# A second cross attention's stacked keys: whole keys on VectorE, masked copies on ScalarE, no cleared buffers

## What was changed

VectorE makes the whole keys of each of the four groups in one operation of 128 x 512, straight from the projection, and ScalarE writes the 16 masked copies: twelve behind the silus of c, four behind the query evictions of e. GpSimd has no part in the keys. The third projection moves ahead of c, the numbers of filler matmuls change, and TensorE waits for each stack where it uses it.

```diff
-        KEY_BANKS = (5, 4, 6, 5)
+        KEY_BANKS = (5, 4, 6, 6)
 # GpSimd
-            pool.wait_ge(loaded["ew"], 16)
-            nc.gpsimd.tensor_tensor(bqs_e[:, :], col("ew", "bq"), col("ew", "selq").broadcast_to([P, GY]),
-                                    ALU.mult).then_inc(S["e_kprep"], 1)
...
-            for g in range(2):
-                pool.wait_ge(S["e_kh"], g + 1)
-                po.did(nc.gpsimd.tensor_scalar(KH[g][:, :], KH[g][:, :], col("ew", "selk"), None, ALU.mult))
-                po.wait()
-                whole = KW[:, g * M:(g + 1) * M]
-                nc.gpsimd.tensor_tensor(whole, KH[g][:, :], whole, ALU.add).then_inc(S["e_kprep"], 1)
...
-            for k in range(2 * JY):
-                nc.gpsimd.memset(KS23[:, k * M:(k + 1) * M].bitcast(f32), 0.0).then_inc(S["e_kprep"], 1)
 # TensorE
+                        if L == "c":
+                            pe.wait_ge(S["e_kprep"], 2)
...
+                    if L == "c" and q == 1:
+                        pe.wait_ge(S["e_kprep"], 4)
+                    if L == "c" and q == 0:
+                        pe.wait_ge(S["e_kprep"], 3)
...
-                keep_clock({"c": 2, "f": 6}[L], {"c": 6, "f": 12}[L])
+                keep_clock({"c": 2, "f": 6}[L], {"c": 3, "f": 12}[L])
...
             e_keys(1)
+            pe.wait_ge(S["norm_var"], nth(LAYERS, "c"))
+            e_keys(2)
...
             pe.wait_ge(S["c_yd"], adds_before(C_INNER, E0 - 2))
-            e_keys(2)
-            pe.wait_ge(S["c_done"], NT)
             e_keys(3)
-            keep_clock(3, 3)
+            keep_clock(3, 7)
...
-            pe.wait_ge(S["e_ks"], HY)
+            pe.wait_ge(S["e_kprep"], 1 + GY)
...
+                pe.wait_ge(S["e_ks"], k + 1)
 # ScalarE
+                    if L == "c" and q < 2 * (GY - 1):
+                        for k in (2 * q, 2 * q + 1):
+                            e_head_keys(k)
...
+            def e_head_keys(k):
+                g, j = k // JY, k % JY
+                act.wait_ge(S["e_kprep"], g + 2)
+                A(keys(k), KW[:, g * M:(g + 1) * M], ACT.Copy, scale=col("ew", "heads", j, j + 1)).then_inc(S["e_ks"], 1)
...
+            for k in range(JY * (GY - 1), HY):
+                e_head_keys(k)
 # VectorE
-            def e_keys(k):
...
-                    V.tensor_scalar(keys(k), KW[:, g * M:(g + 1) * M], col("ew", "heads", j, j + 1), None,
-                                    ALU.mult).then_inc(S["e_ks"], 1)
...
-                    V.scalar_tensor_tensor(out=keys(k, rows=rows), in0=KH[g % 2][rows, :],
-                                           scalar=col("ew", "selk", rows=rows), in1=pb(KEY_BANKS[g], rows=rows),
-                                           op0=ALU.mult, op1=ALU.add).then_inc(S["e_ks"], 1)
+            def e_whole_keys(g):
+                dve.wait_ge(S["e_kh"], g + 1)
+                V.scalar_tensor_tensor(out=KW[:, g * M:(g + 1) * M], in0=KH[g % 2][:, :], scalar=col("ew", "selk"),
+                                       in1=pb(KEY_BANKS[g]), op0=ALU.mult, op1=ALU.add).then_inc(S["e_kprep"], 1)
```

More of the change, by code:

```diff
@@ L1073, in experts @@
                 if L == "c":
-                    e_high_keys(1)
+                    e_high_keys(2)
                 if L == "f":
@@ L1098, in e_high_keys @@
                 if g >= 2:
[L1099 to L1103, removed]
+                    act.wait_ge(S["e_kprep"], g)
+                A(KH[g % 2][:, :].bitcast(f32r), pb(KEY_BANKS[g]), ACT.Copy).then_inc(S["e_kh"], 1)
+            def e_head_keys(k):
+                g, j = k // JY, k % JY
+                act.wait_ge(S["e_kprep"], g + 2)
+                A(keys(k), KW[:, g * M:(g + 1) * M], ACT.Copy, scale=col("ew", "heads", j, j + 1)).then_inc(S["e_ks"], 1)
             e_high_keys(0)
+            e_high_keys(1)
             experts("c", C_INNER)
@@ L1110, in _ @@
             act.wait_ge(loaded["dw"], 16)
-            e_high_keys(2)
+            e_high_keys(3)
             normalise("d")
@@ L1115, in _ @@
             A(XF[:, :], pb(7, 0, N), ACT.Copy).then_inc(S["d_xf"], 1)
-            e_high_keys(3)
             act.wait_ge(S["d_q"], 1)
@@ L1372, in _, with experts @@
             b_add(1)
-            def e_keys(k):
[L1376 to L1381, removed]
-                    V.tensor_scalar(keys(k), KW[:, g * M:(g + 1) * M], col("ew", "heads", j, j + 1), None,
-                                    ALU.mult).then_inc(S["e_ks"], 1)
-                else:
-                    dve.wait_ge(S["e_kprep"], 4 + k - 2 * JY)
-                    dve.wait_ge(S["e_kh"], g + 1)
-                    V.scalar_tensor_tensor(out=keys(k, rows=rows), in0=KH[g % 2][rows, :],
-                                           scalar=col("ew", "selk", rows=rows), in1=pb(KEY_BANKS[g], rows=rows),
-                                           op0=ALU.mult, op1=ALU.add).then_inc(S["e_ks"], 1)
[L1392 to L1400, removed]
+            def e_whole_keys(g):
+                dve.wait_ge(S["e_kh"], g + 1)
+                V.scalar_tensor_tensor(out=KW[:, g * M:(g + 1) * M], in0=KH[g % 2][:, :], scalar=col("ew", "selk"),
+                                       in1=pb(KEY_BANKS[g]), op0=ALU.mult, op1=ALU.add).then_inc(S["e_kprep"], 1)
+            def experts(L, inner, router, weigh, weight):
                 pairs = len(inner)
@@ L1432, in experts @@
                 normalise(L)
+                if L == "c":
+                    dve.wait_ge(loaded["ew"], 16)
+                    V.tensor_scalar(bqs_e[:, :], col("ew", "bq"), col("ew", "selq"), None, ALU.mult).then_inc(S["e_kprep"], 1)
+                    e_whole_keys(0)
                 dve.wait_ge(S[f"{L}_xf"], 1)
@@ L1435, in experts @@
                 router()
+                if L == "c":
+                    e_whole_keys(1)
                 gated(0)
+                if L == "c":
+                    e_whole_keys(2)
                 gated(1)
@@ L1446, in experts @@
                     add(q - late)
-                    if q in between:
-                        next_keys(2)
                 for q in range(pairs - late, pairs):
@@ L1533, in weigh1 @@
                 o.did(last)
-            experts("c", C_INNER, router0, weigh0, lambda i, x: gt[:, 160 + 8 * i + x:161 + 8 * i + x],
-                    between=(3, 4, 5, 6))
+            experts("c", C_INNER, router0, weigh0, lambda i, x: gt[:, 160 + 8 * i + x:161 + 8 * i + x])
             for i in range(NT):
@@ L1544, in _ @@
             V.tensor_scalar(bqs[:, :], col("dw", "bqkv", 0, 1), 1.0 / math.sqrt(D), None, ALU.mult).then_inc(S["d_bq"], 1)
-            next_keys(1)
             normalise("d")
-            next_keys(3)
+            e_whole_keys(GY - 1)
             dve.wait_ge(S["d_k"], 1)
             V.tensor_scalar(KD[:, :], pb(4, 0, N), col("dw", "bqkv", 1, 2), None, ALU.add).then_inc(S["d_kc"], 1)
-            next_keys(1)
             for i in range(NT):
```

## The program it belongs to

```python
k = y @ Wk + bk                                   # y: context, 512 x 96; 16 heads of 8 columns
q = layernorm(x) @ Wq + bq
s = einsum("bhnd,bhmd->bhnm", q, k) / sqrt(8)     # for each head 256 x 512
x = x + einsum("bhnm,bhmd->bnhd", softmax(s), v).reshape(...)   # then a small feed-forward
```

## Where the time went without the edit

| what | value |
|---|---|
| median of 3 runs | 196.71 us (196.65 to 196.79) |
| the profiled execution's own time | 197.69 us |
| its span on the slowest core (core 5) | 195.9 us |
| spans of the eight cores | 190.8 to 195.9 us |
| TensorE (PE) busy | 175.7 us, 90% |
| VectorE (DVE) busy | 118.8 us, 61% |
| ScalarE (ACT) busy | 95.0 us, 48% |
| GpSimd (POOL) busy | 87.6 us, 45% |
| silu in c and f, 128x512 (L1094) | mean 582 ns |
| the chain that ended last, by engine | PE 65%, DVE 13%, ACT 7%, DMA 5%, issue 4%, POOL 4% |

### One profiled run, no edit

How to read it: one execution, slowest core, us unless ns; L and a number is a source line. 1 busy time by engine, 2 the same in 40 slices (tenths; PEclk the granted TensorE clock), 3 DMA queues, 4 the chain that set the end, 5 groups by cost and what they waited for, 6 DMA issues and landing times.

```text
span 195.9 us, 3349 instructions; the slowest of 8 cores (190.8 to 195.9 us)
## 1 busy us (share of the span) xinstructions
PE 175.7 (90%) x1197; PEld 124.1 (63%) x1197; DVE 118.8 (61%) x314; ACT 95.0 (48%) x233; POOL 87.6 (45%) x158
## 2 busy tenths in 40 slices
PE   7479999999998989999996698799999999899992
PEld 2136676677664548949996536454755554499992
DVE  1513676676613476546899778579978411357665
ACT  2233796666942553654224045351867782383340
POOL 2301477666743499417999030359970000114331
PEclk9957999999999999999999669999999999999999
DMA  6899998100000000000000060000000000000000
GB/s 117 203 395 314 317 337 282 38 25 0 0 3 0 0 0 3 0 0 0 3 0 2 0 229 0 0 3 0 0 0 3 0 3 0 0 2 3 0 0 27
DMA packets 2563, 11.31 MB, mean 58 GB/s; under 512 B 274, under 2 KB 787, under 8 KB 1780
## 3 DMA queue, kind: packets, MB, share of 16 engines
q1 hardware_dynamic: 2548, 11.11, 18.1%
HBM read 10.98 MB, written 0.13 MB: 57 GB/s over the span
## 4 chain that ended last, share of the span: by engine, by line
PE 65%; DVE 13%; ACT 7%; DMA 5%; issue 4%; POOL 4%; SPq 1%; DVEq 0%
PE PP L235 60%; DMA a_wv<-in_wv 5%; DVE e_max L1586 3%; POOL a_probs L391 3%; PE PP L521 2%; DVE a_negmax L1246 2%; ACT a_probs L972 2%; PE PP L666 2%; ACT e_probsT L1169 1%; DVE e_k_stacked L1388 1%; PE PP L470 1%; DVE pack_start L1416 1%; DVE e_k_stacked L1382 1%; DVE hidden L1428 1%; DVE a_probsT L1253 1%
## 5 line engine op out<-in xcount | busy, mean ns | idle before, releaser
L354 POOL TENSOR_TENSOR rstd<-var_eps,minus_half 128x2 f32<-128x2 f32 (+1 forms) x7 | 5.3, 756 | 53.0 <-DVE var_eps L1195 47.4
L235 PE MATMUL PP<-ones_for_clock 128*128 128x512 bf16 x85 | 23.5, 417 | 1.3 <-POOL ones_for_clock L376 1.3
L1169 ACT ACTIVATE e_probsT<-PP 128x512 f32<-128x512 f32 x32 | 17.8, 600 | 7.6 <-PE PP L235 7.3
L1586 DVE TENSOR_REDUCE e_max<-PP 128x2 f32<-128x1024 f32 x16 | 19.0, 1220 | 1.7 <-PE PP L235 1.6
L391 POOL TENSOR_SCALAR a_probs<-a_probs,a_recip 128x256 f32<-128x256 f32 x32 | 14.9, 483 | 11.4 <-DVE a_recip L1258 11.3
L972 ACT ACTIVATE a_probs<-PP,a_negmax 128x256 f32<-128x256 f32 x32 | 14.8, 473 | 7.9 <-DVE a_negmax L1246 7.9
L1416 DVE SCALAR_TENSOR_TENSOR pack_start<-PP,router,pack_start 128x128 f32<-128x128 f32 x50 | 14.2, 344 | 6.0 <-PE PP L235 5.9
L235 PEld LDWEIGHTS PP<-ones_for_clock 128*128 128x128 bf16 x85 | 8.3, 105 | 13.0 <-issue 6.0
L1094 ACT ACTIVATE silu<-PP 128x512 f32<-128x512 f32 (+1 forms) x17 | 9.9, 582 | 11.2 <-PE PP L235 11.2
L235 PEld LDWEIGHTS PP<-e_q_with_max,e_k_stacked 128*128 128x128 f32 x64 | 9.2, 188 | 6.6 <-issue 3.7
L235 PE MATMUL PP<-e_q_with_max,e_k_stacked 128*128 128x256 f32 x64 | 13.0, 308 | 0.2 <-ACT e_probsT L1169 0.2
(11 more groups left out here) (256 smaller groups left out, 463.2 us busy)
## 6 DMA issues: line engine op xcount, KB each, us to landing
c_w<-in_w SPq DMA_DIRECT2D x2, 1024.0 KB, 13.9
pack_fw<-in_fw SPq DMA_DIRECT2D x1, 1104.0 KB, 29.9
f_gate<-in_fg SPq DMA_DIRECT2D x1, 1088.0 KB, 22.8
f_up<-in_fu SPq DMA_DIRECT2D x1, 1088.0 KB, 5.2
pack_cw<-in_cw SPq DMA_DIRECT2D x1, 1028.0 KB, 17.9
pack_ew<-in_ew SPq DMA_DIRECT2D x1, 838.0 KB, 20.2
a_wqk<-in_wqk SPq DMA_DIRECT2D x1, 768.0 KB, 11.1
pack_aw<-in_aw SPq DMA_DIRECT2D x1, 768.0 KB, 11.6
```

The source lines that it names most:

```text
L235: return mm_(o, l, r, start=first, stop=last)
L354: nc.gpsimd.tensor_tensor(dst, src, halves[:, 0:src.shape[1]], ALU.pow).then_inc(done, 1)
L1169: A(PTE[k][:, 2 * j * N:(2 * j + 2) * N], pb(turned_bank(u)), ACT.Exp, scale=1.0 / math.sqrt(EY)).then_inc(S["e_exp"], 1)
L1586: V.tensor_reduce(ME[g % 2][:, :].rearrange("p (t j) -> p t j", j=JY)[:, :, j:j + 1], PP[k % 2][:, :].rearrange("p (t m) -> p t m", m=M), ...
```

## Measured

| | before | changed |
|---|---|---|
| median of 4 runs | 196.75 us | 191.12 us |
| lowest run | 196.65 us | 190.82 us |
| the profiled execution's own time | 197.69 us | 191.29 us |
| its span, slowest core | 195.9 us (core 5) | 189.3 us (core 0) |
| spans of the eight cores | 190.8 to 195.9 us | 186.4 to 189.3 us |

What follows compares the result with a forecast made beforehand. It took TensorE as the bound around the change, 15.13 us unbroken, then a wait; 3.8 + 1.0 + 1.6 + 0.4 - 0.4 = 6.4 us saved, taken as 6.0 since another core may be slowest: 190.7 us, range 188.8 to 193.4.

Steps and rivals of the forecast that it cites:

- wait with its last copy, and the last output at half clock: End of expert layer c: removing the wait and last copy saves 3.8 us, the slow clock under the last output about 1.0.
- the third attention's start behind slow projections and a key operation: After layer c's last output: third attention's start stands behind slow projections and a 0.73 us key operation; saves about 1.6 us.
- inside the third attention: In the third attention itself, after layer c: a saving of about 0.4 us.
- third projection ahead of layer c: Head of layer c: the third key projection runs just before the layer's transposes, making them about 0.4 us later.
- hide its copies: Layer c: ScalarE's copies, 1.7 us per pair, should hide in 1.9 us of TensorE, two pairs being free of them.
- hold up the silus: Layer c, strongest opposite case: six pairs each lose 1.2 us, clock falls in gaps, near 197.6 us; slower had chance 0.05.
- The four copies in the second cross attention: After the query evictions, before the first maxima are back: four remaining ScalarE copies, said to cost nothing.

## Afterwards

### Why the prediction was right

The forecast was 190.7 us with a range of 188.8 to 193.4; measured were 191.12 us. It read the end of expert layer c as a stall: one VectorE copy of a masked key, held while GpSimd cleared eight buffers, then TensorE idle, then TensorE at half clock.

**The main cause.** It is that collision, and it was shown. In the kernel before, a VectorE copy of 128x512 from SBUF to SBUF that takes about 0.47 us alone took 3.46 us on seven of eight cores, beside GpSimd's eight clears of 3.79 us together, and layer c's last expert waited for it. With the clears alone moved to a time when VectorE had made its last such copy, the stretch from c's input statistics to the second cross attention fell from 40.3 us on the slowest core to 35.2 us, 5.1 of the 5.9 us that the whole change gains there. With the eight copies alone moved to ScalarE, and the clears left, it was 34.6 us. With eight clears put back into the changed kernel it stayed at 34.4 to 34.5 us. With the copies rewritten as a product of two SBUF inputs, each took 0.68 us in the midst of the clears, and the stretch was 36.5 us. These are times of one stretch in the profiles; the medians of the whole kernel on that chip, 197.52 us before against 193.16 us with the clears moved and 193.05 us with the copies moved, point the same way but scatter by several us from run to run. The Trainium skill, in "SBUF — State Buffer", section "SBUF: two separate sides", calls the port pair between the two engines "an **exclusive lock**, not a bandwidth split", taken by a VectorE operation in a two-port mode, or by one with two SBUF inputs only against a GpSimd operation that reads SBUF. The run with two-input copies agrees with both halves of it: 0.68 us each beside clears, which read nothing, and up to 2.37 us for two copies beside operations that read. The same section has whoever starts first keep the pair "for the whole instruction"; here the copy waited for eight instructions and not for one, and the measurement decides.

**The terms.** By core 5 of before against core 0 after:

| term | forecast | measured |
|---|---|---|
| wait with its last copy, and the last output at half clock | 3.8 + 1.0 | 4.52 |
| the third attention's start behind slow projections and a key operation | 1.6 | 1.53 |
| inside the third attention | 0.4 | 0.24 |
| third projection ahead of layer c | -0.4 | -0.39 |

The last is the time from the input variance to the layer's first matmul, 2.69 us against 2.30. The first is the shortening of layer c, from 26.71 to 22.58 us, with those 0.39 us added back; moving the clears alone gives 3.9 of it. It was read a little high: with the wait gone, TensorE's own work sets the layer's end, in one unbroken piece of 19.25 us. In the second, the number came out but not for both reasons given: the key operation had no part in it, since on a core that kept its full clock the same interval was 2.25 us with the operation in place and 2.21 us without, so all but 0.04 us is the clock. The third was 0.52 us on the cores with a full clock (10.14 against 9.62). It fits the seven stacking operations gone from VectorE there, which no run took away alone. The 0.7 us between the sum of the terms (5.9) and the difference of the spans (6.6) is core 0 of after entering layer c 0.7 us earlier than core 5 of before, which is no part of the change.

**What was sized wrong.** ScalarE was said to hide its copies because 3 x 0.58 = 1.7 us per pair fits in TensorE's 15.13 / 8 = 1.9. ScalarE's side held: where it works without a break, its silus start 1.71 us apart (89.61, 91.33, 93.03 us) with two copies between. TensorE's side was mis-sized: later in the layer the silus start 2.3 us apart, at TensorE's pace (97.03, 99.35, 101.66 us), as they already did in the kernel before; 15.13 us, divided by eight, was not the time of eight pairs: the chain of waits leaves TensorE at 102.8 us, and TensorE's work in the layer went on without a break to 106.0 us. ScalarE so had about 0.5 us idle per pair, where the forecast saw 0.2 to spare. In the first pairs, where TensorE computes gate and up of three pairs ahead, ScalarE had no idle time at all, and its silus came 1.71 us apart where they had come 1.42 us apart before; there the copies did hold up the silus, yet TensorE ran through. The four copies in the second cross attention cost nothing: they end at 125.93 us and ScalarE's next work comes at 128.83.

**The clock.** That its fall followed from the idle time was shown: fillers in the gap kept it at full with the copies as late as ever, and brought the stretch on blocked cores to 38.2 us. What I had not seen is that it isn't one number. After the same gap of 3.3 us one core stayed at 2.4 GHz and lost nothing by the clock; the two worst ran at 1.2 GHz and lost 2.4 us up to the third attention, 2.1 us when that attention had ended. The metric is that of the slowest core, so it paid nearly the full price: over these intervals the whole change was worth 1.8 us on the core where the copies had slipped in between the clears, 3.8 us on the core that kept its clock, and 5.9 us on the two worst. The forecast was worked out from one of those two, and that such a core was the slowest is in part luck: it puts the saving near 6 us, where a core with its clock kept would have put it near 4.

**What stays open.** Why the copies slipped in between the clears on one core of the kernel before, and on three of eight cores in the run with fillers. Their arrival doesn't tell: on all sixteen cores of the two profiles the copy starts 0.60 to 0.61 us behind the first clear. Why the same idle time lowers the clock on one core and not on another. And what the rest of the change is made of, 0.8 us net in this stretch: no run takes it apart.

### What to carry to other kernels

When one VectorE operation in a trace takes several times as long as its siblings, look at what GpSimd does in the same microseconds before looking at its inputs. Either side may be moved: the time of the clears, the engine of the copies, or the copies' form each removed the block here (40.3 us of the stretch became 35.2, 34.6 and 36.5). And compare all cores: the stage in which they differed by more than elsewhere (36.2 to 40.3 us) held both the collision and the clock fall, and the slowest core showed their full price and not the mean one.

### What the hardware showed that I had not expected

A VectorE copy that came during a row of GpSimd clears was not let in at the next clear's end but, on seven of eight cores, only behind all eight of them (3.46 us). Each clear took 0.53 us and started 0.47 us after the one before, so they overlapped. On the eighth core the two copies took 1.12 and 0.82 us, and the two clears beside them 0.80 us each. About the same gap (3.3 to 3.4 us) in TensorE's work was followed by a granted clock of 0.50 on six cores and left it at 1.00 on a seventh. A copy with a scale of 128x512 on ScalarE, from SBUF, takes 0.72 us, but two and a silu of that size fit in 1.71 us; VectorE makes the copy in 0.47 us alone and in 0.65 to 0.96 us beside GpSimd's casts and subtractions. The same copy written with two SBUF inputs takes 0.68 us on VectorE beside clears.
